# Graph attention by sorted edges: four sort chunks of unequal size, a narrower first network, later memsets

### Which function is being tuned?

```python
h = x @ kernel
logits = leaky_relu(concat([h[src], h[dst]]) @ kernel_attention, 0.2)
scores = exp(clip(logits, -2.0, 2.0))
alpha = scores / segment_sum(scores, src)[src]
x = layernorm(x + segment_sum(h[dst] * alpha[:, None], src))
# layer 1: messages (x @ W_in)[src] * filter(edge_attr) * C, summed by dst, two dense layers, residual, layer norm
```

### What does the change do?

The chunks have 512, 912, 904 and 904 tiles (128, 228, 226 and 226 sets). The first is sorted by a network of 512 columns instead of 1024; each of its sets then spans two rows of the sorted order, so it has two source windows: two window loads, two partial sums of two tiles each and two adds. Since the second sort has 181 moves and the first chunk 128 sets, some sets take two moves (`moves`). GpSimd's memset of `ones` and `hv_rows` waits for VectorE's first sign operations, and the memset of `acc` for the fourth step of the first sort. SyncE stores the bases of the next chunk four sets ahead of it instead of seven. The line that says which nodes are final is set anew.

```diff
-CHUNKS = 4
-CHUNK_TILES = TILES // CHUNKS
-CHUNK_SETS = CHUNK_TILES // UNIT
+WIN_SLOTS = 8
+CHUNK_TILES, CHUNK_LOG = (512, 912, 904, 904), (9, 10, 10, 10)
+CHUNKS = len(CHUNK_TILES)
+CHUNK_ROWS = [t * P >> g for t, g in zip(CHUNK_TILES, CHUNK_LOG)]
+CHUNK_PARTS = [UNIT * 2 * P >> g for g in CHUNK_LOG]
...
-LINE_RISE, LINE_LAG = 62.5, 120.0
+LINE_RISE, LINE_LAG = 55.8, 150.0
...
+        def windows(n):
+            k = chunk_of(n)
+            first = WINDOW_AT[k] + (n - SET_AT[k]) * CHUNK_PARTS[k]
+            return range(first, first + CHUNK_PARTS[k])
...
+        def due(n):
+            k = chunk_of(n)
+            if k + 1 == CHUNKS:
+                return n - LATE + 1
+            pace = max(1.0, len(PLANS[k + 1][0]) / (SET_AT[k + 1] - SET_AT[k] - SLOTS - 5))
+            return math.ceil((n - SET_AT[k] + 1) * pace)
+
+        def moves(n):
+            return due(n) - (due(n - 1) if n - 1 >= SET_AT[chunk_of(n)] else 0)
...
# SyncE
-                base = sp.value_load(base_row[0:1, n:n + 1], min_val=0, max_val=NODES_P - WIN0)
-                reached(sp, z_ready, n - SLOTS + 1)
-                sp.dma_start(uw[j], u_d[bass.ds(base, WIN0)].unsqueeze(0).to_broadcast([P, WIN0])).then_inc(uw_in[j], 16)
+                for w in windows(n):
+                    j = w % WIN_SLOTS
+                    base = sp.value_load(base_row[0:1, w:w + 1], min_val=0, max_val=NODES_P - WIN0)
+                    if w >= WIN_SLOTS:
+                        sp.wait_ge(z_ready, set_with(w - WIN_SLOTS) + 1)
+                    sp.dma_start(uw[j], u_d[bass.ds(base, WIN0)].unsqueeze(0).to_broadcast([P, WIN0])).then_inc(uw_in[j], 16)
...
# GpSimd
             pool.iota(lane_i[:], [[0, 1]], base=0, channel_multiplier=1).then_inc(pool_set, 1)
+            pool.wait_ge(signs_ready, 2)
             pool.memset(ones[:], 1.0)
             pool.memset(hv_rows[0], 1.0)
             pool.memset(hv_rows[1], 1.0).then_inc(pool_set, 1)
+            pool.wait_ge(sorting, 4)
             pool.memset(acc[:], 0.0).then_inc(pool_set, 1)
...
# VectorE
-                base = dve.value_load(base_row[0:1, n:n + 1], min_val=0, max_val=NODES_P - WIN0)
-                dve.wait_ge(summed, n + 1)
-                reached(dve, added, n)
-                window = acc[:, :, bass.ds(base, WIN0)]
-                nc.vector.tensor_tensor(window, window, sums_of[n % 2], ALU.add).then_inc(added, 1)
+                for i, w in enumerate(windows(n)):
+                    base = dve.value_load(base_row[0:1, w:w + 1], min_val=0, max_val=NODES_P - WIN0)
+                    dve.wait_ge(summed, n + 1)
+                    reached(dve, added, w)
+                    window = acc[:, :, bass.ds(base, WIN0)]
+                    nc.vector.tensor_tensor(window, window, sums_of(n)[:, :, i], ALU.add).then_inc(added, 1)
...
                     masks(n)
+                    for _ in range(moves(n) - 1):
+                        next(turn, None)
                     if n >= 1:
                         shares(n - 1)
...
# TensorE
-                for n in range(k * CHUNK_SETS, min((k + 1) * CHUNK_SETS, REAL_SETS)):
+                for n in range(SET_AT[k], min(SET_AT[k + 1], REAL_SETS)):
+                    for _ in range(moves(n) - 1):
+                        next(turn, None)
                     if n >= 1:
                         sums(n - 1)
                     next(turn, None)
...
# ScalarE
                 pairs(n)
+                for _ in range(moves(n) - 1):
+                    next(turn, None)
                 if n >= 1:
                     grow(n - 1)
...
+                next(turn, None)
```

More of the change, by code:

```diff
@@ L50 @@
 SLOTS = 7
-CHUNKS = 4
-CHUNK_TILES = TILES // CHUNKS
-CHUNK_SETS = CHUNK_TILES // UNIT
-SETS = CHUNKS * CHUNK_SETS
+WIN_SLOTS = 8
+LOG_P = 7
+CHUNK_TILES, CHUNK_LOG = (512, 912, 904, 904), (9, 10, 10, 10)
+CHUNKS = len(CHUNK_TILES)
+CHUNK_ROWS = [t * P >> g for t, g in zip(CHUNK_TILES, CHUNK_LOG)]
+CHUNK_PARTS = [UNIT * 2 * P >> g for g in CHUNK_LOG]
+TILE_AT = [sum(CHUNK_TILES[:k]) for k in range(CHUNKS + 1)]
+SET_AT = [t // UNIT for t in TILE_AT]
+WINDOW_AT = [2 * sum(CHUNK_ROWS[:k]) for k in range(CHUNKS + 1)]
+SETS, WINDOWS = SET_AT[-1], WINDOW_AT[-1]
+assert TILE_AT[-1] == TILES
 PAD_SETS = (EDGES_P - N_EDGES) // (UNIT * P)
@@ L177, in reached, with sort_plan @@
         engine.wait_ge(sem, value)
-def sort_plan():
+def sort_plan(log_cols):
     plan, steps, turns, where = [], 0, 0, 0
@@ L203, in sort_plan @@
         put("key", k)
-    for level in range(1, LOG_COLS + 1):
+    for level in range(1, log_cols + 1):
         put("flip", 1 << level)
@@ L210, in sort_plan @@
         if level < LOG_P:
-            half(range(LOG_COLS - 1, LOG_P - 1, -1))
+            half(range(log_cols - 1, LOG_P - 1, -1))
             turn("to_rows", level)
             half(range(LOG_P - 1, -1, -1))
-    half(range(LOG_COLS - 1, LOG_P + 1, -1))
+    half([log_cols - 1])
     put("turn", 0, None)
@@ L227, in attend @@
 def attend(nc, c, e, src, dst, weight, x, xT, kernel, kernelT, att, w_in, hv, u_d, acc, x1, h1):
-    PLAN, SORT_STEPS, SORT_TURNS = sort_plan()
-    assert len(PLAN) < CHUNK_SETS - 2 * SLOTS
+    PLANS = [sort_plan(g) for g in CHUNK_LOG]
+    FIRST_STEP = [sum(p[1] for p in PLANS[:k]) for k in range(CHUNKS + 1)]
+    FIRST_TURN = [sum(p[2] for p in PLANS[:k]) for k in range(CHUNKS + 1)]
     with ExitStack() as ctx:
@@ L246, in attend @@
         keys = [one(f"keys{q}", [P, COLS]) for q in range(2)]
-        place_i, lane_i = one("place_i", [P, P], I32), one("lane_i", [P, 1], I32)
+        lane_i = one("lane_i", [P, 1], I32)
         lane_sign, sign_row = one("lane_sign", [P, 1]), one("sign_row", [P, LOG_P, P])
@@ L256, in attend @@
         off = one("off", [P, TILES])
-        base_row = one("base_row", [1, SETS], I32)
+        base_row = one("base_row", [1, WINDOWS], I32)
         rows_all = one("rows_all", [P, SLOTS, UNIT, HW])
         masks_all, lows_all = one("masks_all", [P, 2, UNIT * WIN0]), one("lows_all", [P, 2, UNIT * WIN0])
-        shares_uw = one("shares_uw", [P, (2 * UNIT + SLOTS) * WIN0])
+        shares_uw = one("shares_uw", [P, (2 * UNIT + WIN_SLOTS) * WIN0])
         kw, kT, att_sb = one("kw", [P, D + 2]), one("kT", [P, D]), one("att_sb", [P, 2])
@@ L265, in attend @@
         ps_base, ps_win = psum("ps_base", [P, 512]), psum("ps_win", [P, 512])
-        base_d = nc.dram_tensor("at_base_d", [SETS], I32, kind="Internal")
+        place_i = base_diag[:, 0, :].bitcast(I32)
+        base_d = nc.dram_tensor("at_base_d", [WINDOWS], I32, kind="Internal")
         rows = [rows_all[:, j] for j in range(SLOTS)]
         share = [shares_uw[:, q * UNIT * WIN0:(q + 1) * UNIT * WIN0].rearrange("p (t x) -> p t x", t=UNIT) for q in range(2)]
-        uw = [shares_uw[:, (2 * UNIT + j) * WIN0:(2 * UNIT + j + 1) * WIN0] for j in range(SLOTS)]
+        uw = [shares_uw[:, (2 * UNIT + j) * WIN0:(2 * UNIT + j + 1) * WIN0] for j in range(WIN_SLOTS)]
         u_out = shares_uw[0:1, 0:NB * P]
@@ L297, in attend @@
             sem(n) for n in ("dst_sorted", "offsets_ready", "based", "base_moved"))
-        gathered, uw_in = ([sem(f"{n}{j}") for j in range(SLOTS)] for n in ("gathered", "uw_in"))
+        gathered, uw_in = ([sem(f"{n}{j}") for j in range(of)] for n, of in (("gathered", SLOTS), ("uw_in", WIN_SLOTS)))
         z_ready, bent_ready, grown_ready, mask_ready, share_ready, summed, added = (
@@ L308, in attend @@
         ALL_IDS = 32 + 5 * 16
-        LATE = (CHUNKS - 1) * CHUNK_SETS
+        LATE = SET_AT[CHUNKS - 1]
         def final_from(u):
@@ L317, in chunk_cols, with chunk_of, set_with, sums_of @@
         def chunk_cols(k):
-            return slice(k * CHUNK_TILES, (k + 1) * CHUNK_TILES)
+            return slice(TILE_AT[k], TILE_AT[k + 1])
+        def chunk_of(n):
+            return max(k for k in range(CHUNKS) if SET_AT[k] <= n)
+        def windows(n):
+            k = chunk_of(n)
+            first = WINDOW_AT[k] + (n - SET_AT[k]) * CHUNK_PARTS[k]
+            return range(first, first + CHUNK_PARTS[k])
+        def set_with(w):
+            k = max(k for k in range(CHUNKS) if WINDOW_AT[k] <= w)
+            return SET_AT[k] + (w - WINDOW_AT[k]) // CHUNK_PARTS[k]
+        def sums_of(n):
+            parts = CHUNK_PARTS[chunk_of(n)]
+            return ps_agg[:, n % 2, 0:2 * parts * WIN0].rearrange("p (k i x) -> p k i x", k=2, i=parts)
+        def due(n):
[6 more added lines that the diff above has]
+            return due(n) - (due(n - 1) if n - 1 >= SET_AT[chunk_of(n)] else 0)
         def set_tiles(n):
@@ L323, in halves, with lifted_upper @@
         def halves(t, dist):
-            v = t[:].rearrange("p (n h x) -> p n h x", h=2, x=dist)
+            v = t.rearrange("p (n h x) -> p n h x", h=2, x=dist)
             return v[:, :, 0, :], v[:, :, 1, :]
-        HALVES = sum(kind in ("flip", "half") for kind, *_ in PLAN)
+        HALVES = [sum(kind in ("flip", "half") for kind, *_ in plan) for plan, _, _ in PLANS]
         def upper(t, size):
```

(113 more changed lines are left out.)

31 lines of the change are left out of this document (13 added, 18 removed).

### What does the profiler show before the change?

The page is one execution under the profiler, slowest core; times in us unless marked ns, Lnnn a source line. Parts: engine busy times, 40 slices in busy tenths (PEclk is TensorE's granted clock), DMA queues, the critical chain, the costliest instruction groups (busy, mean ns, idle before and its releaser), DMA issues. The chain is left out here.

```text
span 8433.6 us, 116387 instructions
## 1 busy us (share of the span) xinstructions
PE 6442.6 (76%) x32392; PEld 5444.9 (65%) x32392; DVE 3657.8 (43%) x10402; ACT 2554.7 (30%) x6553; POOL 6129.9 (73%) x6474
## 2 busy tenths in 40 slices
PE   3577777777777777787877887878877878788887
PEld 1577766777677776777765666656665666566655
DVE  8655545555455554333343333333333333333333
ACT  1344444444444443444431111111111111111111
POOL 1577777777777777777757777777777777777776
PEclk7555555555555555555568888888888888888887
DMA  3233333333333333333322333333333333333332
GB/s 94 46 63 63 63 62 63 63 63 63 63 63 63 63 63 63 77 83 82 82 75 78 81 82 82 84 84 81 82 84 84 81 80 84 84 82 82 84 84 70
DMA packets 462777, 626.43 MB, mean 74 GB/s; under 512 B 228547, under 2 KB 304842, under 8 KB 461656
## 3 DMA queue, kind: packets, MB, share of 16 engines
q0 software_dynamic: 206336, 427.94, 22.0%
q1 hardware_dynamic: 204732, 165.31, 8.2%
q10 hardware_dynamic: 51100, 25.89, 1.1%
HBM read 592.75 MB, written 25.90 MB: 73 GB/s over the span
## 5 line engine op out<-in xcount | busy, mean ns | idle before, releaser
L418 POOL DMA_INDIRECT at_rows_all<-hv,dst_i x3224 | 3052.9, 947 | 1223.6 <-issue 969.5
L1365 POOL DMA_INDIRECT co_h_src<-h,co_src_i x3224 | 3051.2, 946 | 1044.2 <-issue 994.8
L754 PE MATMUL at_ps_agg<-at_shares_uw,at_rows_all 128*128 128x80 f32 x6448 | 1561.1, 422 | 970.1 <-DVE at_shares_uw L543 968.6
L754 PEld LDWEIGHTS at_ps_agg<-at_shares_uw,at_rows_all 128*128 128x128 f32 x6448 | 1411.0, 322 | 1109.7 <-DVE at_shares_uw L543 1094.4
L1430 DVE TENSOR_TENSOR co_msg<-co_ps_f,co_h_src 128x512 f32<-128x512 f32 x806 | 557.3, 691 | 2595.0 <-issue 1237.3
L1554 ACT ACTIVATE co_hid<-co_ps_hid,co_b_sb 128x512 f32<-128x512 f32 x806 | 553.6, 687 | 3350.8 <-PE co_ps_hid L1489 3350.7
L857 ACT ACTIVATE at_ps_z<-at_shares_uw,at_rows_all 128x80 f32<-128x80 f32 x3224 | 871.8, 316 | 2269.7 <-DMA at_rows_all<-hv,dst_i 1756.6
L1512 PE MATMUL co_ps_agg<-co_share,co_msg 128*128 128x64 f32 x6448 | 948.3, 295 | 756.3 <-DVE co_msg L1430 755.8
L756 PE MATMUL at_ps_agg<-at_shares_uw,at_ones 128*128 128x80 f32 x6448 | 1499.7, 412 | 0.0
L1497 PEld LDWEIGHTS co_ps_f<-co_w_sb,co_hid 128*128 128x128 f32 x6448 | 1169.0, 226 | 410.9 <-issue 352.6
L756 PEld LDWEIGHTS at_ps_agg<-at_shares_uw,at_ones 128*128 128x128 f32 x6448 | 1429.4, 325 | 0.0
(11 more groups left out here) (162 smaller groups left out, 3237.2 us busy)
## 6 DMA issues: line engine op xcount, KB each, us to landing
co_at<-in_attr SPq DMA_DIRECT2D x403, 256.0 KB
at_rows_all<-hv,dst_i POOLq DMA_INDIRECT x3224
co_h_src<-h,co_src_i POOLq DMA_INDIRECT x3224
at_shares_uw<-u_d SPq DMA_DIRECT2D x806, 40.0 KB, 2.9
hv<-at_rows_all ACTq DMA_DIRECT2D x14, 458.5 KB, 5.9
at_rows_all<-in_xT SPq DMA_DIRECT2D x14, 448.0 KB, 4.6
at_keys<-in_x SPq DMA_DIRECT2D x14, 448.0 KB, 3.7
x<-at_sign_row ACTq DMA_DIRECT2D x14, 448.0 KB, 3.2
```

The lines of the kernel that those rows point to most:

```text
L418: pool.indirect_dma_start(rows[j][:, t, :], None, hv[:, :], bass.IndirectOffsetOnAxis(e["dst_i"][:, n * UNIT + t:n * UNIT + t + 1], 0)).th ...
L754: nc.tensor.matmul(sums_of[q][:, 0], rows[j][:, t, 0:D], share[q][:, t, :], start=t == 0, stop=t == UNIT - 1)
L1365: pool.indirect_dma_start(h_src[q][:, t, :], None, h1[:, :], bass.IndirectOffsetOnAxis(src_i[q][:, t:t + 1], 0)).then_inc(gathered[2 * q + ...
```

### How fast was the old version?

| | |
|---|---|
| time, median of 3 runs | 8433.98 us |
| profiled execution, its own time | 8435.57 us |
| its span | 8433.6 us |
| busy: PE / PEld / DVE / ACT / POOL | 76% / 65% / 43% / 30% / 73% |
| gathers of layer 0 (POOL L418) | 3224, 3052.9 us busy, 947 ns each; idle before them 1223.6 us, of it "issue" 969.5 us |
| 250 to 500 us | PE 165.43, DVE 143.85, ACT 107.33, POOL 175.65 us busy, granted clock 0.50 |
| 500 to 1000 us | PE 377.75, DVE 267.29, ACT 232.39, POOL 377.81 us busy, granted clock 0.52 |

### What happened to the run time?

Faster: a run takes 1.3% less time than it did.

The changed kernel takes 8322.15 us (median, 8318.01 to 8327.93) against 8436.51 us of the kernel before on the same chip: ratio 0.9865, 95% interval 0.9848 to 0.9882, 114 us less. In the profiled executions the span was 8433.6 us before and is 8320.5 after.

What follows compares the result with a forecast made beforehand. GpSimd's gathers were taken to set layer 0's pace, after a prefix that nothing hides. The prefix terms (20, 90 and 20 us less, 13 lost) sum to 117 us less; with 20 us charged for the first chunk: 8337 us, 8300 to 8395.

Steps and rivals of the forecast that it cites:

- the prefix: Work ahead of the first gather, hidden by nothing: 117 us less in sum, first gather near 151 instead of 268 us.
- GpSimd paces the sets: Layer 0: one gather every 1.25 us, 4.99 us for a set of four, while DVE idles about 2 us a set.
- Memsets held back: Before the first sort: eight bit operations took 5.8 us each during GpSimd's memset; holding it back starts the sort 20 us earlier.
- Narrower network: First sort: 144 steps at 1.33 us become 128 at 0.80, 90 us less; thirteen turns from 3.3 to 1.8, 20 less.
- TensorE's projections of the node rows ahead of the first turn: First sort: twelve projections stand ahead of the first turn, so DVE waits about 13 us.
- First chunk at the edge: First chunk's sets: a two-step set and a single-step set take about 9.6 us together against 9.98; 20 us charged.
- The strongest way to slower: First chunk: hand-overs between DVE, ScalarE and TensorE make every set 6.1 us or more, about 130 us, 8447 us; slower 0.04.

### Why was the prediction right, and where a term was off?

The forecast was 8337 us with a range of 8300 to 8395; 8322.15 us was measured. The main cause is the prefix, the work that stands alone ahead of the first gather: the first gather starts 117.5 us earlier (150.7 instead of 268.2 us; forecast 117), and the rest of layer 0 is paced by GpSimd's gathers, so nearly all of that reaches the end (114 us). Some 97 us of it come from the narrower first network and 22 from the held-back memsets.

- **GpSimd paces the sets: right.** Gathers still start every 1.25 us (median). With the memsets not held back the first gather came 22.0 us later and the last one 22.0 us later too: that delay ahead of the first gather reached the last one undiminished.
- **Memsets held back, 20 us forecast: right.** The sort starts at 10.1 us instead of 32.4. Two of eight small VectorE operations had stood 21.1 us, both at the same time (from 5.92 us), beside a memset of 21.1 us that started at 5.80 us; the forecast's "5.8 us each" was the mean of a group with a median of 0.93 us, and its 20 us rest on the group's 23.4. The Trainium skill's page "SBUF — State Buffer", section "Who interferes with whom", says that GpSimd and VectorE share one pair of ports, that the one that issues first holds it for its whole instruction when VectorE runs in a mode that uses both of its pairs, and that `tensor_scalar` can be among the operations concerned while one with two SBUF inputs is held up by GpSimd's reads only. The traces agree on both: two of the bit operations, which are `tensor_scalar`, took 21.1 us beside the memset and all eight 0.22 without it, and the sort's two-input steps kept their 0.80 us while the same memset ran beside them from 10.95 us on.
- **Narrower network, 110 us for the sort's steps and for its turns (TensorE transposes the keys), less 13 for the projections: right.** With a 1024-column network put back for the first chunk, and the slow path that this calls for left out, the first gather came at 247.6 us, and the time was 92.6 us above the changed kernel's on the same chip. A step starts every 0.80 us, as estimated from 1.33; a turn costs 1.9 us (1.21 of waiting, 0.69 of copy).
- **TensorE's projections of the node rows ahead of the first turn, 13 us lost: right.** VectorE waited 13.25 us at the first turn against 1.21 at most later ones. With the projections spread over twice as many moves that wait was 1.21 us and the first gather at 134.7 us, 16 us earlier; the other 4 us are mainly eight later turns that waited 0.75 us instead of 1.21, at a granted clock of mostly 0.83 to 1.00 instead of 0.50.
- **First chunk at the edge, 20 us charged because some sets take two moves of the second sort: the term that was mis-sized.** It cost 6 us (4040.3 against 4034.3 us from first to last gather). The chain through such a set was judged about rightly: two moves in nearly each set gave 5.9 us a set where 6.1 was estimated, and cost 62 us by the ratio; a set with two moves and one with one took about 10.2 us where 9.6 was estimated, over the 9.98 of GpSimd's eight gathers. What the sum left out is that GpSimd works seven slots ahead. The sets' consumers did fall behind, their shares from 14 to 28 us after the gathers by set 102, but the slots took up all but the last of it: GpSimd waited for the sums only three times beyond its usual 0.30 us, for 0.97, 2.44 and 1.24 us. As the second sort ended, with set 116 of the chunk's 128, the consumers caught up, to 9.8 us by set 125. With one window a set instead of two (and the wide first network) they lagged by at most 14.6 us and the sets took 4033.5 us, so the 6 us go with the second window.
- **The strongest way to slower, hand-overs between the engines that make every set of the first chunk take 6.1 us, and 8447 us in all: it did not come about,** as the pattern of one and two moves takes about 10.2 us for two sets, by the starts of ScalarE's first operation of a set near 265 us (264.62 and, two sets on, 274.84), against 9.98 of GpSimd. With two moves nearly everywhere it came about in mild form (0.9938 of the time before instead of 0.9865).

The remaining 2 to 3 us between the last gather (111.5 us earlier) and the measured time are not explained, and need no cause: the changed kernel's own runs spread over 10 us (8318 to 8328).

### What carries over to other kernels?

Work that stands alone ahead of a paced pipeline costs its full length: measure the start of the first paced instruction, and shorten that. A stage that is slower than the pacing engine for a while cost here only what the buffers ahead of it couldn't hold, so charge it the lag it builds up to the release of a slot less the slots' length in time, not the sum of its excesses. And when the lone stage shrinks, look at what else stands in its queues: here the projections, unchanged, became a 12 us wait, and a pair of small operations had waited 21 us for a memset that nobody needed yet.

### What was not expected of the hardware?

TensorE's granted clock was 0.57 to 0.60 on average between 350 and 500 us of the changed kernel and 0.50 in 200 to 350 us; 0.50 is the lower of its two levels (1.2 of 2.4 GHz). No run shows whether the time depended on it in those sets. In the first sort it did matter: the clock stood at 0.99 to 1.00 while projections ran, up to 70 us, and at 0.50 from then on, and with the projections spread over twice as many moves, at mostly 0.83 to 1.00, eight turns waited 0.46 us less each. And the median gather was 944 ns in some traces and 947 in others, of the same code on GpSimd and on the same chip (944 with the memsets not held back, 947 with the projections spread): over 3224 gathers some 8 us, about half of the 16 us that the spread projections saved.
